# Last stage of a graph network kernel: bias on POOL, another order of the last chunks, part of the output on DVE

### What is the reference?

```python
x1 = layernorm(x + elu(segment_sum(typed_linear(x[src], W_w, etype), dst) + x @ W_res + b_res))
def conv(h, W, b):                       # GCN: symmetric norm, self loops
    return segment_sum((h @ W)[s] * (dis[s] * dis[d])[:, None], d) + b
h = relu(batch_norm(conv(x1, W1, b1)))
h = relu(batch_norm(conv(h, W2, b2)))
h = relu(conv(h, W3, b3))
h = conv(h, W3, b3)                      # the last conv
return layernorm(x1 + h)                 # the finish that the change touches
```

### Which lines change?

The bias b3 is loaded once more at the start, as a row on all 128 partitions (`b3_row`). POOL waits for both loads of x1 and adds that row to x1 in three operations (blocks 0 to 3, 4 to 16, 17 to 24), each of which raises `k_xb`. ACT's `with_bias` is gone: PE turns the chunk straight from `S`. PE adds sources 17 to 20 to a chunk two chunks ahead of its last four sources, and turns chunk c behind them, before the sums of chunk c+1. DVE does `rows(c)` right after it has evacuated chunk c (for c up to 4), and the first `rows` wait for `k_xb` 1, the second for 3. The output has seven buffers instead of four, and two of the four blocks of group 5 are normalised by DVE (`halves`).

```diff
--- before.py
+++ after.py
@@ -157,6 +157,7 @@
         Wres = sb("Wres", [P, F], F32)
         bres = sb("bres", [1, F], F32)
         cols = sb("cols", [P, 7], F32)
+        b3_row = sb("b3_row", [P, F], F32)
         scl = sb("scl", [P, 16], F32)
         row_col = sb("row_col", [P, TB * NB], I32)
         rel_col = sb("rel_col", [P, KT], F16)
@@ -280,6 +281,7 @@
         s_cst = sem("s_cst")
         s_w = sem("s_w")
         s_w1 = sem("s_w1")
+        s_b3 = sem("s_b3")
         s_x = [sem(f"s_x{q}") for q in range(4)]
         s_sf = sem("s_sf")
         s_st = sem("s_st")
@@ -880,7 +882,8 @@
         k_mx = sem("k_mx")
         k_x1l = sem("k_x1l")
 
-        k_fa = sem("k_fa")
+        k_xb = sem("k_xb")
+        k_fd = sem("k_fd")
         k_ft = sem("k_ft")
         k_fv = sem("k_fv")
         k_fs = sem("k_fs")
@@ -900,7 +903,7 @@
         x1b = Aflat[:, 0:(NB - S1) * 2 * F].bitcast(F32).rearrange("p (c f) -> p c f", f=F)
         wabs = sb("wabs", [P, F], F32)
         wf = Aflat[:, DW:DW + 8 * 512].bitcast(F32).rearrange("p (a w) -> p a w", a=4)
-        of = Aflat[:, 3 * DW:3 * DW + 2 * OB * 512].bitcast(F32).rearrange("p (a w) -> p a w", a=OB)
+        of = Aflat[:, 3 * DW:3 * DW + 2 * NGR * 512].bitcast(F32).rearrange("p (a w) -> p a w", a=NGR)
         mvf = sb("mvf", [P, 4, 4, 2], F32)
         sdf = sb("sdf", [P, 4, 4], F32)
 
@@ -980,6 +983,11 @@
                     for i in range(*tiles_of(last, q)):
                         gather_in(pool, i, row_col[:, TB * j + i:TB * j + i + 1], xtab, ghl, k_ld[q],
                                   EREST if TB * j + i == KT - 1 else P)
+            pool.wait_ge(s_b3, 16)
+            pool.wait_ge(k_x1l, 32)
+            for rows, a, e in ((x1a, 0, 4), (x1a, 4, S1), (x1b, 0, NB - S1)):
+                nc.gpsimd.tensor_tensor(rows[:, a:e, :], rows[:, a:e, :],
+                                        b3_row[:].unsqueeze(1).to_broadcast([P, e - a, F]), ALU.add).then_inc(k_xb, 1)
 
         def quick_sp(sp):
             sp.sem_inc(k_x1s, 16)
@@ -1020,11 +1028,13 @@
             sp.dma_start(x1b, x1_dram[S1 * P:NPAD, :].rearrange("(c p) f -> p c f", p=P)).then_inc(k_x1l, 16)
             for g in range(NGR):
                 sp.wait_ge(k_fo, g + 1)
+                if g == NGR - 2:
+                    sp.wait_ge(k_fd, 1)
                 if g < NGR - 1:
                     sp.dma_start(out[g * 512:(g + 1) * 512, :].rearrange("(c p) f -> p c f", p=P),
-                                 of[:, g % OB, :].rearrange("p (c f) -> p c f", f=F)).then_inc(k_out[g % OB], 16)
+                                 of[:, g, :].rearrange("p (c f) -> p c f", f=F)).then_inc(k_out[g % OB], 16)
                 else:
-                    sp.dma_start(out[g * 512:N, :], of[0:LAST, g % OB, 0:F]).then_inc(k_out[g % OB], 16)
+                    sp.dma_start(out[g * 512:N, :], of[0:LAST, g, 0:F]).then_inc(k_out[g % OB], 16)
             for b in range(OB):
                 sp.wait_ge(k_out[b], 16 * ((NGR + OB - 1 - b) // OB))
 
@@ -1187,28 +1197,15 @@
             def outputs(g):
                 w = min(4, NB - 4 * g)
                 act.wait_ge(k_fm, g + 1)
-                if g >= OB:
-                    act.wait_ge(k_out[g % OB], 16 * (g // OB))
-                for k in range(w):
-                    v = nc.scalar.activation(of[:, g % OB, k * F:(k + 1) * F], wf[:, g % 4, k * F:(k + 1) * F],
+                for k in range(w // 2 if g == NGR - 2 else w):
+                    v = nc.scalar.activation(of[:, g, k * F:(k + 1) * F], wf[:, g % 4, k * F:(k + 1) * F],
                                              ACT.Identity, bias=nshift[:, g % 4, k:k + 1], scale=sdf[:, g % 4, k:k + 1])
                 v.then_inc(k_fo, 1)
-            def with_bias(g):
-                w = min(512, NPAD - 512 * g)
-                act.wait_ge(k_se, NCH * 3 + g + 1)
-                if g >= 2:
-                    act.wait_ge(k_ft, g - 1)
-                nc.scalar.activation(U[:, (g % 2) * 512:(g % 2) * 512 + w], S[:, 512 * g:512 * g + w], ACT.Identity,
-                                     bias=cols[:, 6:7], scale=1.0).then_inc(k_fa, 1)
-            act.wait_ge(k_jd, NJ * 3)
-            act.wait_ge(k_x1s, 16 * NB + 16)
-            for g in range(NGR + 2):
+            for g in range(NGR + 1):
                 if g < NGR:
-                    with_bias(g)
-                if 1 <= g <= NGR:
-                    roots(g - 1)
-                if g >= 2:
-                    outputs(g - 2)
+                    roots(g)
+                if g:
+                    outputs(g - 1)
 
         def quick_dve(dve, vq):
             dve.sem_inc(k_yl, 1)
@@ -1448,13 +1445,23 @@
                 v.then_inc(k_fv, 1)
                 if g:
                     scales(g - 1)
-            for c in range(NCH):
+            def halves():
+
+                g = NGR - 2
+                for k in (2, 3):
+                    v = nc.vector.tensor_scalar(of[:, g, k * F:(k + 1) * F], wf[:, g % 4, k * F:(k + 1) * F],
+                                                mvf[:, g % 4, k, 0:1], sdf[:, g % 4, k:k + 1], ALU.subtract, ALU.mult)
+                v.then_inc(k_fd, 1)
+            for c in range(NCH - 1):
                 evacuate(c)
-                if c == 1:
-                    dve.wait_ge(k_x1l, 32)
-                if c >= 1:
-                    rows(c - 1)
+                if c < 2:
+                    dve.wait_ge(k_xb, 2 * c + 1)
+                if c < NCH - 2:
+                    rows(c)
+            evacuate(NCH - 1)
+            rows(NGR - 2)
             rows(NGR - 1)
+            halves()
             scales(NGR - 1)
 
         def quick_pe(pe):
@@ -1746,23 +1753,26 @@
 
             def turn_rows(g):
                 w = min(4, NB - 4 * g)
-                pe.wait_ge(k_fa, g + 1)
+                pe.wait_ge(k_se, NCH * 3 + g + 1)
                 if g >= 2:
                     pe.wait_ge(k_fv, g - 1)
                 ps = pst if g % 2 else acc[:, 0, :].rearrange("p (c f) -> p c f", f=F)
                 for k in range(w):
-                    v = nc.tensor.transpose(ps[:, k, :], U[:, (g % 2) * 512 + k * F:(g % 2) * 512 + (k + 1) * F],
+                    v = nc.tensor.transpose(ps[:, k, :], S[:, 512 * g + k * F:512 * g + (k + 1) * F],
                                             ident)
                 v.then_inc(k_ft, 1)
-            for g in range((S1 + 7) // 4, NJ + 1):
-                pe.wait_ge(k_jf, NJ * 2 + g)
-                if g < NJ:
-                    job(g, four)
-                finish_chunk(0, range(4 * g - 7, 4 * g - 3), last=(g == NJ))
-            for c in range(1, NCH):
-                finish_chunk(c, range(S1, NB))
-                turn_rows(c - 1)
-            turn_rows(NGR - 1)
+            pe.wait_ge(k_jf, NJ * 3 - 1)
+            job(NJ - 1, four)
+            for c in (0, 1):
+                finish_chunk(c, range(S1, S2), last=False)
+            pe.wait_ge(k_jf, NJ * 3)
+            for c in range(NCH):
+                finish_chunk(c, range(S2, NB))
+                if c + 2 < NCH:
+                    finish_chunk(c + 2, range(S1, S2), last=False)
+                    turn_rows(c)
+            for g in (NGR - 2, NGR - 1):
+                turn_rows(g)
 
         def tail_of(eng, tile, at, v, done):
 
@@ -1814,6 +1824,7 @@
                 sp.dma_start(Wc[:, j, :], w).then_inc(s_w1, 16)
             for j, v in enumerate((b1, g1, be1, b2, g2, be2, b3)):
                 sp.dma_start(cols[:, j:j + 1], v.rearrange("(f a) -> f a", a=1)).then_inc(s_w1, 16)
+            sp.dma_start(b3_row[:], bass.AP(tensor=b3.tensor, offset=b3.offset, ap=[[0, P], [1, F]])).then_inc(s_b3, 16)
 
             bad = unsorted(sp)
             with sp.If(bad == 0):
```

### What does the profiler show before the change?

How to read it: one execution, slowest core, us unless ns; L and a number is a source line. 1 busy time by engine, 2 the same in 40 slices (tenths; PEclk the granted TensorE clock), 3 DMA queues, 4 the chain that set the end, 5 groups by cost and what they waited for, 6 DMA issues and landing times.

```text
span 823.0 us, 17656 instructions
## 1 busy us (share of the span) xinstructions
PE 672.7 (82%) x4412; PEld 407.4 (50%) x4412; DVE 476.6 (58%) x2221; ACT 282.3 (34%) x537; POOL 410.3 (50%) x428
## 2 busy tenths in 40 slices
PE   0287888888877777776698889798999999989994
PEld 0154555555555555555555555463554455444542
DVE  6856999999999998999653323325101511151145
ACT  2131555555555545545422222231301111021125
POOL 6777777777777777777777777720000000000000
PEclk9995888888888888899799999999999999999998
DMA  7412211222112221222122122211000000000022
GB/s 187 141 54 59 61 59 57 57 57 58 57 57 59 59 57 57 60 59 58 55 63 60 56 59 57 62 56 54 0 0 0 1 0 1 0 0 1 0 80 83
DMA packets 30678, 41.20 MB, mean 50 GB/s; under 512 B 9661, under 2 KB 21882, under 8 KB 30514
## 3 DMA queue, kind: packets, MB, share of 16 engines
q0 software_dynamic: 13712, 27.55, 11.8%
q1 hardware_dynamic: 15196, 11.09, 4.6%
q10 hardware_dynamic: 1734, 2.14, 1.0%
HBM read 35.68 MB, written 5.06 MB: 50 GB/s over the span
## 4 chain that ended last, share of the span: by engine, by line
PE 43%; POOL 30%; issue 12%; DVE 7%; DMA 5%; ACT 2%; SPq 0%; DVEq 0%; ACTq 0%; POOLq 0%
POOL R L971 29%; PE acc L1699 18%; PE acc L1593 6%; PE acc L1731 5%; DMA R<-scaled_rows,row_col 4%; PE acc L1535 2%; PE pst L1485 2%; PE pst L1685 2%; PE acc L1562 1%; DVE R L1312 1%; DMA A<-in_x_dram 1%; DVE R L1310 1%; POOL A L1846 1%; PE acc L1542 1%; DVE R L818 1%
## 5 line engine op out<-in xcount | busy, mean ns | idle before, releaser
L971 POOL DMA_INDIRECT R<-scaled_rows,row_col x399 | 384.7, 964 | 121.7 <-issue 117.1
L1593 PE MATMUL acc<-R 128*128 128x384 f16 (+13 forms) x1402 | 215.3, 287 | 55.8 <-DMA R<-scaled_rows,row_col 49.3
L1312 DVE TENSOR_SCALAR R<-iota,key_col 128x125 f16<-128x125 f16 x625 | 173.3, 283 | 0.0
L1310 DVE TENSOR_SCALAR R<-iota,lo_col 128x128 f16<-128x128 f16 x625 | 162.5, 265 | 13.6 <-PE acc L1562 8.3
L1593 PEld LDWEIGHTS acc<-R 128*128 128x128 f16 x1402 | 110.9, 106 | 96.5 <-issue 30.4
L1321 DVE TENSOR_SCALAR R<-iota,rel_col 128x384 f16<-128x384 f16 x416 | 135.6, 337 | 36.3 <-PE acc L1593 34.0
L1699 PE MATMUL acc<-A,Yhl 128*128 x784 | 150.6, 353 | 0.0
L1105 ACT ACTIVATE A<-acc 128x500 f32 (+2 forms) x157 | 91.5, 584 | 154.7 <-PE acc L1562 153.6
L1562 PE MATMUL acc<-R 128*128 128x125 f16 x625 | 112.7, 248 | 27.0 <-DVE R L1312 19.4
L818 DVE SCALAR_TENSOR_TENSOR Yhl<-pst,dcc,Yhl 128x128 f32 (+1 forms) x81 | 23.5, 346 | 167.9 <-ACT Yhl L1158 142.2
L1699 PEld LDWEIGHTS acc<-A,Yhl 128*128 x784 | 69.9, 98 | 77.9
(11 more groups left out here) (189 smaller groups left out, 530.0 us busy)
## 6 DMA issues: line engine op xcount, KB each, us to landing
R<-scaled_rows,row_col POOLq DMA_INDIRECT x399
x_rows<-U SPq DMA_DIRECT2D x25, 64.0 KB
R<-degree_roots SPq DMA_DIRECT2D x1, 1600.0 KB, 6.3
U<-in_x_dram SPq DMA_DIRECT2D x24, 64.0 KB
out_dram<-A SPq DMA_DIRECT2D x6, 256.0 KB, 2.8
A<-in_x_dram ACTq DMA_DIRECT2D x2, 420.0 KB, 5.3
scaled_rows<-A SPq DMA_DIRECT2D x2, 420.0 KB
A<-in_x_dram ACTq DMA_DIRECT2D x2, 360.0 KB, 7.0
```

Source lines behind the costliest of these rows:

```text
L971: pool.indirect_dma_start(out=where[0:n, i, :], out_offset=None, in_=rows[:, :], in_offset=bass.IndirectOffsetOnAxis(ap=index[0:n], axis=0 ...
L1310: nc.vector.tensor_scalar(aoh[:, t % AHS, 0:P], iota16[:, 0:P], lo_col[:, bass.ds(c, 1)], None, ALU.is_equal)
L1312: nc.vector.tensor_scalar(aoh[:, t % AHS, P:P + KEYS], iota16[:, 0:KEYS], key_col[:, bass.ds(c, 1)], None, ALU.is_equal).then_inc(k_ao, 1)
L1593: v = nc.tensor.matmul(acc[:, h % 2, (c0 - HALF * h) * T:(c1 - HALF * h) * T], rows[:, i, part * F:(part + 1) * F], oh[:, i % OHS, (c0 - b ...
```

### What were the times without the change?

| what | value |
| --- | --- |
| time, median of 3 | 824.94 us (824.53 to 825.14) |
| profiled execution, its own time | 824.94 us |
| its span, mean granted TensorE clock | 823.0 us, 0.913 |
| busy over the span: PE, DVE, ACT, POOL | 82%, 58%, 34%, 50% |
| POOL's last work | about 570 us: idle in all later slices |
| last source block's operand ready, PE starts on sources 21 to 24 | 788.30 us |
| x1's two loads issued on SP | 785.65 us (blocks 0 to 16), 786.56 us (blocks 17 to 24) |
| first `rows` operation of DVE | 794.36 us |
| last instruction's end on ACT, start of the last store | 818.61 us, 818.67 us |

### What happened to the run time?

Run time went up by 0.64%.

The changed kernel takes 829.37 us, median of 5 runs (828.26 to 830.56), beside 824.56 us for the kernel before: a ratio of 1.0064, with a 95% interval of 1.0047 to 1.0081. Timed once more beside other runs of before it gave 828.14 against 823.17 us, 1.0065 (1.0051 to 1.0079). By these ratios it is slower by 5.3 us (0.0064 x 824.6, 0.0065 x 823.2), 4.2 to 6.5 by the second interval; the medians alone differ by 4.8 and 5.0 us.

A forecast was written before the change was run, and what follows sets the result against it. PE was taken to set the pace in the last 35 us, 3.89 us a chunk. Rows of group 5 4.8 us later, less 0.8 for the shorter tail, gave 4.0 us slower: 828.9 us, range 826.2 to 830.4.

The forecast's parts named there:

- DVE loses its slack: Last stage: evacuation, turn and rows follow one another, 3.8 to 3.9 us a chunk, so early delays reach the end in full.
- x1 lands near 794.2 us, and the second rows wait for all three additions until 801.5: Last stage: POOL starts after x1's second load, near 794.2; its additions take 3.4 to 7.0 us, holding the second rows.
- the slow end: POOL's additions: 2.2 ns an element, the select's rate, 7.0 us in all, taken because they read two f32 operands.
- Four rings of 3.9 us and 0.2 to the rows of group 5: Last stage, from 801.5: four rounds and a split operation put group 5's rows at about 817.3 against 812.55, 4.8 later.
- Two output operations less on ACT, 0.8 us: Tail: two of ACT's last nine output operations, 0.40 us each, go away, so the tail is about 0.8 us shorter.
- sum of 4.0 us: Whole kernel: group 5's rows 4.8 us later, less 0.8 for the shorter tail, make it 4.0 us slower.
- The other side: x1 with its bias in time, 0.7 us faster: Last stage: x1 with bias ready near 793, group 5's rows at 812.6, tail 0.8 shorter, 824.2 us; faster given 0.05.

### Why was the prediction right, and where it missed?

**The outcome.** The change made the kernel 5.3 us slower by the ratio to the runs of before beside it (4.8 and 5.0 us by the medians: 829.37 against 824.56 us at first, 828.14 against 823.17 in a second timing), and 828.9 us was predicted. The main cause is POOL's bias addition to x1 together with the new order of DVE's work: DVE can't start on the second chunk's rows (adding x1 to the turned chunk, with the mean and variance of each row) before the additions end at 801.53 us, and in the new order it can't catch up. With the additions left out and the new order kept, the kernel took as long as before (ratio 0.9996, 0.9985 to 1.0007). With the additions kept and the old order put back, it did too (0.9998, 0.9984 to 1.0012). Only both together cost time that can be measured.

**"DVE loses its slack": right.** In the kernel before DVE was idle 0.96 us in each chunk of 3.89 us, because PE turned one chunk while DVE evacuated the next. In the changed kernel evacuation, turn and rows of a chunk follow one another and form a ring. A delay put into it comes out at the end: when the second rows were let go 2.33 us earlier, by one changed wait, the last output came 2.25 us earlier, and when the additions were left out, the second rows came 4.02 us and the last output 3.82 us earlier. In the old order, a delay of 3.4 us at the second rows had shrunk to 0.06 us at the sixth.

**"x1 lands near 794.2 us, and the second rows wait for all three additions until 801.5": right.** POOL started at 794.30 us, and the second rows at 801.56 us, released by the third addition, which works on blocks that these rows don't read. The additions had been bounded by other POOL operations at 1.07 to 2.2 ns an element, 3.4 to 7.0 us, and the slow end was taken. From 794.2 that gives 801.2, and the forecast said 801.5 without naming the last 0.3 us. They took 7.3 us for 3200 elements: 2.47 ns each in the operation of 512, 2.22 in that of 1664, 2.30 in that of 1024. The Trainium skill, page "GPSIMD Engine Reference", section "Elementwise — side-by-side cycle accounting", gives 4497 ns for a `tensor_tensor` add of 2048 fp32 elements, which makes 2.20 ns each. The trace agrees, with some more for each on short operations.

**"Four rings of 3.9 us and 0.2 to the rows of group 5" (the sixth chunk): the term was too large.** The forecast counted four rounds of evacuation, turn and rows from the second chunk's rows to the sixth's. The four took 3.69, 3.89, 3.68 (the fifth chunk's rows start at 812.82 us) and 3.75 us, an operation split in two included: 15.0 us instead of 15.8. The turn and its handovers had been put at 0.9 us. From the end of an evacuation to the next rows it was 0.76 us (804.49 to 805.25), so the ring by itself is 3.69 us, 0.2 less than PE's 3.89 and not as long; only in the second round did DVE wait longer, 0.96 us, as PE still had sums to do before the turn. So the rows of group 5 began at 816.57 us and not at 817.3.

**"Two output operations less on ACT, 0.8 us": right in the changed kernel.** From the rows of group 5 to the last output it was 5.29 us instead of 6.06. With the additions and the old order, the last output ended 0.72 us sooner, but in the profiled execution the last store started only 0.74 us after that, behind another store whose issue took 1059 ns. The time of that kernel (ratio 0.9998, 0.9984 to 1.0012) can't tell a gain of 0.7 us from none.

**What the forecast did not have.** Its sum of 4.0 us was made of the last stage alone, and that stage lost 3.3 us (4.1 to the rows of group 5, less 0.8). The measured loss is larger by about 2 us (0.9 to 3.2 by the interval, 1.5 to 1.6 by the medians), of which the forecast had nothing. That it came so close to the measured time is thus in part luck: a last stage put 0.7 us too long made up for part of a loss that the forecast left out. Where these 2 us lie stays open. Loading b3's row at the start, the only work added ahead of the last stage, gave a ratio of 1.0004 (0.9988 to 1.0020) by itself, so it is not shown to be the cause. The kernels without the additions and with the old order have the same first stages and show no such loss. The one with the changed wait was 2.2 us slower than before with a last stage 1.08 us longer. So the missing time seems to go with the additions and the new order together, but no run shows how. One candidate that was not tested is PE's clock: after PE had waited 2.03 us for DVE, the granted clock fell to 0.50, and one chunk's sums took 4.86 us instead of 3.62. In the two profiles DVE came to these sums later still, so it cost nothing there; whether it does in other executions is not known.

**"The other side: x1 with its bias in time, 0.7 us faster".** Without any addition the first rows still waited 2.7 us for the load, and the last output ended 0.49 us earlier than before, with no difference in time that can be measured.

### What carries over to other kernels?

Before an engine's work is put directly behind what it feeds on, look at its idle time in each round: here 0.96 us of 3.89 was what made good a delay of 3.4 us, and the order that used it up turned the same delay into lost time. Work moved to an idle engine is free only if its result is there when it is read; here it could not start before x1's load had landed. A wait on a later step than the reader needs should be the first thing to look for where a releaser works on another part of the data: one number changed gave back 2.3 of 3.3 us in the last stage. There is a second such wait here, which no run changed: POOL waits for both loads of x1, and its first two additions read only what the first brings, which by its one record in the profile landed 6.9 us after its issue at 785.57 us, so near 792.5 us and not 794.2.

### What did the runs show of the hardware?

DVE's addition of 512 elements (one operand from PSUM, one from SBUF) took 0.69 us beside one of POOL's additions and 0.68 to 0.69 us without any, so the two engines did not visibly hinder each other here. PE's granted clock stayed at 1.00 from 785 to 798 us in the changed kernel and fell to 0.50 (1.2 GHz) after PE had stood idle for 2.03 us; 16 matmuls then took 4.86 us instead of 3.62. With the second rows let go earlier PE stood idle 2.00 us at the same place, and the clock stayed at 1.00. Up to the last stage, the profiled executions of kernels with the same instructions differed by up to 3.2 us (783.67 to 786.90), while the last stage of the changed kernel repeated within 0.01 us: differences of a microsecond are to be read from the stage, not from the span.
